# Reordering inside the steps of two attentions, with the mask made in the second prologue

**Profiler page.** How to read it: one execution, slowest core, us unless ns; L and a number is a source line. 1 busy time by engine, 2 the same in 40 slices (tenths; PEclk the granted TensorE clock), 3 DMA queues, 4 the chain that set the end, 5 groups by cost and what they waited for, 6 DMA issues and landing times.

```text
span 1034.3 us, 21962 instructions
## 1 busy us (share of the span) xinstructions
PE 905.6 (88%) x8517; PEld 799.3 (77%) x8517; DVE 666.1 (64%) x1398; ACT 479.9 (46%) x798; POOL 351.9 (34%) x262
## 2 busy tenths in 40 slices
PE   3689876759989999999858799877899999999997
PEld 3577765647889999999846678765788888888886
DVE  5666556456557777777665645644966666666666
ACT  2544443644327767776535565475222322223222
POOL 3132222204745888888531201110112122221210
PEclk9799898988999999999968999998999999999998
DMA  7109410001545888888550000100000000100002
GB/s 209 50 2 247 114 67 2 3 0 42 194 147 165 240 222 226 230 232 231 120 151 22 22 2 3 48 12 7 16 16 31 15 30 15 30 15 30 15 0 82
DMA packets 46115, 85.48 MB, mean 83 GB/s; under 512 B 6240, under 2 KB 33120, under 8 KB 45920
## 3 DMA queue, kind: packets, MB, share of 16 engines
q0 software_dynamic: 14784, 46.44, 16.3%
q1 hardware_dynamic: 31264, 38.09, 12.3%
HBM read 63.73 MB, written 20.79 MB: 82 GB/s over the span
## 4 chain that ended last, share of the span: by engine, by line
PE 59%; DVE 11%; issue 10%; ACT 7%; POOL 7%; DMA 5%; SPq 0%; DVEq 0%; POOLq 0%; ACTq 0%
PE bank L1261 31%; PE bank L1297 9%; PE bank L1457 4%; PE bank L1463 3%; PE bank L1356 3%; PE bank L1498 2%; POOL summed L430 2%; POOL sorted_x L411 2%; PE bank L1430 2%; DMA summed<-y_sb,tile_to 2%; ACT prob L641 2%; POOL w_raw L394 2%; PE bank L1508 2%; DMA w_raw<-in_fw,w_idx 1%; DVE xT_lo L800 1%
## 5 line engine op out<-in xcount | busy, mean ns | idle before, releaser
L369 POOL TENSOR_TENSOR w_hi<-w_raw,zero_col 128x768 fp32r<-128x768 f32 (+1 forms) x20 | 31.9, 1595 | 348.1 <-PE bank L1297 244.3
L1261 PE MATMUL bank<-xT_hi,w_hi 128*128 128x512 f32 x352 | 141.3, 401 | 5.2 <-DVE hid L993 3.0
L1261 PE MATMUL bank<-xT_lo,w_hi 128*128 128x512 f32 x352 | 140.8, 400 | 0.0
L1261 PE MATMUL bank<-xT_hi,w_lo 128*128 128x512 f32 x352 | 140.7, 400 | 0.0
L980 DVE SCALAR_TENSOR_TENSOR xres<-bank,gate,xres 128x256 f32<-128x256 f32 x320 | 132.7, 475 | 1.2 <-PE bank L1297 1.2
L590 ACT ACTIVATE act_sb<-bank 128x512 f32<-128x512 f32 x88 | 52.6, 598 | 171.0 <-PE bank L1261 171.0
L993 DVE TENSOR_TENSOR hid<-bank,act_sb 128x512 f32<-128x512 f32 x88 | 60.8, 691 | 109.4 <-ACT act_sb L590 109.1
L1261 PE MATMUL bank<-xsT_hi,w_hi 128*128 128x256 f32 x368 | 106.3, 289 | 2.2 <-DVE xsT_lo L947 1.5
L430 POOL DMA_INDIRECT summed<-y_sb,tile_to x46 | 98.6, 2143 | 26.7 <-issue 12.3
L1297 PE MATMUL bank<-w_hi,hid_hi 128*128 128x256 f32 x352 | 100.1, 284 | 5.4 <-DVE hid_lo L1001 5.3
L1261 PE MATMUL bank<-xsT_hi,w_lo 128*128 128x256 f32 x368 | 103.4, 281 | 0.0
(11 more groups left out here) (199 smaller groups left out, 2270.6 us busy)
## 6 DMA issues: line engine op xcount, KB each, us to landing
w_raw<-in_fw SPq DMA_DIRECT2D x18, 384.0 KB, 3.0
sorted_x<-empty_row SPq DMA_DIRECT2D x2, 2967.0 KB, 19.9
xs<-sorted_x SPq DMA_DIRECT2D x23, 258.0 KB, 3.2
ctx_raw<-in_ctxT SPq DMA_DIRECT2D x8, 512.0 KB, 4.3
summed<-empty_row SPq DMA_DIRECT2D x1, 2304.0 KB, 26.5
xres<-in_x SPq DMA_DIRECT2D x4, 512.0 KB, 7.4
aw_raw<-in_aw SPq DMA_DIRECT2D x8, 256.0 KB, 3.6
xn_all<-summed SPq DMA_DIRECT2D x4, 512.0 KB, 5.6
```

The lines of the kernel that those rows point to most:

```text
L369: nc.gpsimd.tensor_tensor(w_hi[par][:, 0:W], raw, zero_col[:].to_broadcast([P, W]), ALU.subtract).then_inc(f["w_hi"], 1)
L1261: last = nc.tensor.matmul(dst, lh, rh, start=(i == 0), stop=(i == len(pairs) - 1))
```

**Timings so far.**

| what | before |
|---|---|
| median of 3 runs | 1038.68 us (1035.95 to 1040.98) |
| the profiled execution | 1036.05 us, span 1034.3 us |
| busy: TensorE, VectorE, ScalarE, GpSimd | 88%, 64%, 46%, 34% |
| first attention, prologue and steps, 0 to 205 us | TensorE busy 149.2 of 205 us |
| end of its tail, router and shared experts' start, 205 to 250 us | TensorE busy 32.5 of 45 us |
| 250 to 490 us (experts) | TensorE busy 235.6 of 240 us |
| 540 to 715 us (second attention) | TensorE busy 147.8 of 175 us |
| 715 us to the end (second experts) | TensorE busy 306.6 of 319 us |

**Computes.**

```python
x = x + _L0_xattn_ref(_layernorm(x), ctx_1024, ctx_1024, ...)
x = x + _L0_ffn_ref(_layernorm(x), ...)          # 8 experts, 2 chosen, one shared
x = x + _L1_xattn_ref(_layernorm(x), ctx_1024, mask_BxS2_ff1, ...)
x = x + _L1_ffn_ref(_layernorm(x), ...)          # 16 experts, 4 chosen, 2 shared

# inside an attention (L1; L0 rotates q and k and has no mask)
q = (query @ Wq.T + bq) * scaling
k = key @ Wk.T + bk
v = key @ Wv.T + bv
scores = jnp.einsum('bhtd,bhsd->bhts', qh, kh) + add_mask
out = jnp.einsum('bhts,bhsd->bhtd', jax.nn.softmax(scores, axis=-1), vh)
return out @ Wo.T + bo

def _layernorm(x, axis=-1, eps=1e-05):
    m = jnp.mean(x, axis=axis, keepdims=True)
    v = jnp.var(x, axis=axis, keepdims=True)
    return (x - m) / jnp.sqrt(v + eps)
```

**Change tried.** Nothing is computed otherwise; instructions move in the engines' lists. The mask row gets a place of its own under `xT_hi`, is loaded when the first layer's shared expert is done, and `first_constants` moves from step 11 of the first attention to the prologue of the second. In both prologues the order of statistics, scales, builds and banks for turned rows is changed. In the steps, the next layernorm's statistics move from the ends of steps 11 (two blocks) and 14 to the heads of steps 10, 11 and 14; the query halves of the first attention, and `normal`, move from the ends of ScalarE's steps to the heads; the second attention's last two row blocks are added, measured and square-rooted in its prologue; and the router products of TensorE's last step come behind its projection. In the diff below a "..." stands between hunks.

```diff
...
         xres = sb(ctx, "xres", [P, B, D], F32)
+        early = ExitStack()
+        mask_f = sb(early, "mask_f", [P, TOK], F32)
+        early.close()
         xT_hi = sb(ctx, "xT_hi", [P, KT, TOK], F32R)
...
         xn = sb(at, "xn", [P, 2, BLK, D], F32)
-        mask_f = at_gap[:, 16:16 + TOK]
         aw_raw = sb(at, "aw_raw", [P, 2, KT * D], F32)
...
         s_set = sem("s_set")
+        s_mask = sem("s_mask")
         s_vset = sem("s_vset")
...
                 return ((4, 5), (2, 3), (4, 5), (6, 5))[n][k]
-            if n < 2 + (m == 0):
-                return 6 + k if m or n == 2 else 2 * n + k
-            return 4 + k
+            if m == n == 0:
+                return k
+            return (6 if (m, n) in ((0, 2), (2, 0), (2, 1)) else 4) + k
 
...
             def later_constants():
-                sp.dma_start(mask_f, maskrow.to_broadcast([P, TOK])).then_inc(s_in, 16)
                 sp.dma_start(mask_col[:], maskrow.rearrange("o (b t) -> (o t) b", t=S),
...
                     tile_x(0, 1)
+                    sp.wait_ge(f["acc"], STEPS * BLK)
+                    sp.dma_start(mask_f[:], maskrow.to_broadcast([P, TOK])).then_inc(s_mask, 16)
                     with sp.Fori(0, PAIRS - 1) as pair:
...
                     if b == 1 and l == 0:
-                        pool.wait_ge(s_in, 16 * 10)
+                        pool.wait_ge(s_in, 16 * 9)
                     if b in (1, 3, 5, 10):
...
                 for t in range(BLK):
-                    dst = xn_all[:, BLK * n + t, 0:D] if m == 1 else xn[:, n % 2, t, :]
+                    dst = xn_all[:, BLK * n + t, 0:D] if m % 2 else xn[:, n % 2, t, :]
                     nc.scalar.activation(dst, xres[:, BLK * n + t, :], ACT.Identity, bias=shift[:, n, t:t + 1],
...
                     for b in range(B + 2):
+                        made, before = build_at(l, b), build_at(l, b - 1) if b else None
                         if b >= 2:
                             output_high(b - 2)
+                        for item in before[1:] if before and l == 0 else ():
+                            if item in (Q0, Q1):
+                                unit_out(before[0], item)
+                        if b == 5:
+                            normal(2 * l, 3)
+                        if l == 1 and b == 1:
+                            normal(2, 2)
+                        if b in (14, 15, B):
+                            normal(2 * l + 1, b - 14)
                         if b < B:
...
                             low_copy(b + 1)
-                        made, before = build_at(l, b), build_at(l, b - 1) if b else None
-                        for item in before[1:] if before and l == 0 else ():
-                            if item in (Q0, Q1):
-                                unit_out(before[0], item)
                         for item in made[1:] if made and l == 1 else ():
...
                             high(2 * l, made[0])
-                        if l == 0 and b == 4:
-                            normal(0, 3)
-                        if l == 1 and b in (1, 4):
-                            deviation(2, 2 + b // 4)
-                        if l == 1 and b in (2, 6):
-                            normal(2, 2 + b // 4)
                         if b in ((2, 5), (2, 6))[l]:
...
                             deviation(2 * l + 1, 1)
-                        if b in (13, 14):
-                            if l == 0:
-                                act.wait_ge(s_vset, 3)
-                            normal(2 * l + 1, b - 13)
-                        if b == 15:
+                        if b == 14:
                             deviation(2 * l + 1, 2)
...
                             high(2 * l + 1, 0)
-                            normal(2 * l + 1, 2)
                             high(2 * l + 1, 1)
...
                     high(0, 0)
-                    for n in range(1, NBLK):
-                        deviation(0, n)
+                    deviation(0, 1)
                     normal(0, 1)
                     weights_high(range(2, NW))
-                    normal(0, 2)
                     high(0, 1)
...
                         unit_out(0, item)
+                    deviation(0, 2)
+                    deviation(0, 3)
+                    normal(0, 2)
                     high(0, 2)
...
                     weights_high(range(KV_WEIGHTS))
-                    act.wait_ge(s_vset, 3)
                     weights_high(range(KV_WEIGHTS, NW))
...
                     normal(2, 0)
+                    act.wait_ge(s_vset, 3)
                     high(2, 0)
...
                     high(2, 1)
+                    deviation(2, 2)
+                    deviation(2, 3)
                 attend()
...
             def first_constants():
-                dve.wait_ge(s_in, 16 * 10)
-                nc.vector.tensor_scalar(mask_b[:], mask_f, 1.0, -BIG, ALU.not_equal, ALU.mult).then_inc(s_vset, 1)
+                dve.wait_ge(s_in, 16 * 9)
+                dve.wait_ge(s_mask, 16)
+                nc.vector.tensor_scalar(mask_b[:], mask_f[:], 1.0, -BIG, ALU.not_equal, ALU.mult).then_inc(s_vset, 1)
                 nc.vector.tensor_scalar(mask_col[:], mask_col[:], 1.0, -BIG, ALU.not_equal, ALU.mult).then_inc(s_vset, 1)
...
                             lowest(b + 1)
-                        if l == 1 and b in (2, 5):
-                            scales(2, 2 + b // 4)
+                        if b in (10, 11, 14):
+                            next_statistics((10, 11, 14).index(b))
                         if b == 13:
...
                             scales(2 * l + 1, 1)
+                        if b == 15:
+                            scales(2 * l + 1, 2)
                         made = build_at(l, b)
...
                             made_item(made[0], made[1])
-                        if b == B:
-                            scales(2 * l + 1, 2)
                         if b >= 2:
...
                             low(2 * l, build_at(l, b)[0])
-                        if l == 1 and b in (0, 2):
-                            tiles_back(2 + b // 2)
-                            statistics(2, 2 + b // 2)
-                        if l == 0 and b == 11:
-                            first_constants()
-                        if b == 11:
-                            next_statistics(0)
-                            next_statistics(1)
-                        if b == 14:
-                            next_statistics(2)
                         if b == B:
...
                 if l == 0:
-                    for n in range(2):
-                        dve.wait_ge(s_x[n], 16)
-                        statistics(0, n)
-                        if n == 0:
-                            scales(0, 0)
+                    dve.wait_ge(s_x[0], 16)
+                    statistics(0, 0)
+                    scales(0, 0)
                     weights_low(range(2))
...
                     picks()
-                    pick_rows()
+                    dve.wait_ge(s_x[1], 16)
+                    statistics(0, 1)
                     dve.wait_ge(s_first, 16 * 3)
-                    for item in (K0, K1):
+                    unit_build(0, K0)
+                    scales(0, 1)
+                    for item in (K1, Q0, Q1):
                         unit_build(0, item)
+                    low(0, 1)
                     for n in range(2, NBLK):
...
                         statistics(0, n)
-                    for n in range(1, NBLK):
-                        scales(0, n)
-                    for item in (Q0, Q1):
-                        unit_build(0, item)
-                    low(0, 1)
                     weights_low(range(2, NW))
                     lowest(0)
+                    for n in range(2, NBLK):
+                        scales(0, n)
+                    pick_rows()
                     for item in (V0, V1):
...
                     weights_low(range(KV_WEIGHTS))
+                    first_constants()
                     pick_rows()
...
                     tiles_back(1)
-                    low(2, 0)
                     statistics(2, 1)
+                    low(2, 0)
                     scales(2, 1)
-                    for item in (Q0, Q1):
-                        unit_build(0, item)
+                    tiles_back(2)
+                    statistics(2, 2)
+                    unit_build(0, Q0)
+                    tiles_back(3)
+                    statistics(2, 3)
                     lowest(0)
                     low(2, 1)
+                    scales(2, 2)
+                    scales(2, 3)
                     lowest(1)
...
                 for t in range(BLK):
-                    src = xn_all[:, BLK * n + t, 0:D] if m == 1 else xn[:, n % 2, t, :]
+                    src = xn_all[:, BLK * n + t, 0:D] if m % 2 else xn[:, n % 2, t, :]
                     last = nc.tensor.transpose(bank[ln_bank(m, n, k)][:, P * t:P * (t + 1)],
...
                                 rows_turned(2 * l + 1, 0, k)
```

(31 more changed lines are left out.)

**After the run.** The kernel now needs 2.7% less time.

The kernel after takes 1010.04 us (median of 10 runs, 1007.64 to 1013.79), the kernel before 1039.17 us in the same series (10 runs, 1032.01 to 1043.19). The ratio is 0.9732, 95% interval 0.9706 to 0.9758: about 28 us less. The forecast was 1020 us, with 1011 to 1031 as its range.

The account below looks back on a forecast made before the run. TensorE was taken as the long engine, with gains only from gaps in prologues and single steps: -7 -1.5 -3 -4 -4 -3 -0.5 +1 +3 = -19 us, 1038.7 to 1019.7. Predicted 1020 us, range 1011 to 1031.

Parts of the forecast that it names:

- Step 11 of the first attention: First attention: moving the mask and spreading two blocks' statistics shrinks TensorE's 6.35 us gap to 0.9 and spares slow products, -7 us.
- The query halves: First attention: moved from behind the exponentials to the step head, where ScalarE waits anyway, -3 us over three uses.
- The second attention's first steps: Second attention's early steps: a square-root table load, its return load and two residual additions with statistics leave the loop, -4 us.
- Later statistics in the second attention: Second attention's later steps: moving the next layernorm's statistics gains, -3 us.
- The third statistics of the first attention: First attention: third statistics placed ahead of the output instead of behind the residual, -1.5 us.
- The first prologue: First attention's prologue: keys and queries built ahead of the statistics of blocks 2 and 3, scores some 4 us earlier.
- The tails: Ends of both attentions: the new order gains, -0.5 us together.
- The mask in the second prologue: Second attention's prologue: mask plus copy just fill VectorE's wait for the tile sums, charged +1 us.
- The reserve of +3 us for new head work: New work at step heads and an extra table load may give back 3 us.

**Why the prediction was right in direction and too small in size.**

The forecast was 19 us faster, to 1020 us, from the gaps in single steps and prologues. The kernel went from 1039.17 to 1010.04 us, 28 to 29 us faster, just below the forecast's lower bound of 1011 us.

**The main cause.** In each step the transposed scores wait for the low part of an earlier batch's turned output, which ScalarE and VectorE split. Work that VectorE or ScalarE did at a step's end, behind the residual or the exponentials, stood ahead of that split and held TensorE up. The change takes four pieces of such work away from there, and by the medians these four are the whole gain: with the mask and two statistics back at the end of step 11, the query halves back behind the exponentials, and the second attention's last two row blocks back in its steps, the kernel took 1038.13 us, ratio 1.0010 (0.9986 to 1.0033) to the kernel before. Beside them the new first prologue and the third statistics gain 2.5 and 1.6 us in the trace and the new first tail loses 2.4, which the medians do not resolve.

**Step 11 of the first attention, forecast -7 us.** Right in mechanism, somewhat small. With both mask and statistics back there the kernel took 1023.7 us, and the first attention lost 8.9 us; between steps 11 and 13 the kernel before and after differ by 8.5 us. About 2.1 us of that are products at a low clock behind the stand (2.4 us in the run with both put back): from 169 to 175 us the kernel before had a granted clock of 0.58, near the lower of the two levels (1.2 of 2.4 GHz), after TensorE had been busy 0.04 us in 6.2; the kernel after has 1.00 from 150 to 160 us. What the forecast took wrongly is the mask's own length. Its 3.56 us were 1.22 us of work held up by GpSimd. Made one step later, at the head or at the end of the step, it took 1.22 us and cost nothing (1009.18 and 1011.0 us). Leaving the first attention was not needed to save its time; leaving the end of step 11 was, where GpSimd's split held it up by some 2.3 us and VectorE's wait was only 0.26 us.

**The query halves, forecast -3 us over three uses.** This step failed, by size. The forecast priced them by their 2.44 us on the chain and did not follow what stood behind them on ScalarE: turned rows and the output's high part, and through these the next transposed scores, which then run slow. The steps from 6 to 11 became 7.0 us shorter. Of these 1.4 us are not the halves' but TensorE's clock in step 6: it was granted at 0.72 in the kernel before and at 1.00 after, and kernels that do not differ there show either. With the halves alone put back the first attention lost 9.9 us, in two of the three places, of which 2.8 us are such low clock in steps 6 and 10, ahead of the halves. So they are worth 5.6 to 7 us, about twice the forecast. At the head of the step they end about when the exponentials can start. The median of that run, 1015.04 us, is 5.0 us above the changed kernel's, with overlapping intervals; the size in the steps rests on single traces.

**The second attention's first steps, forecast -4 us.** Failed by size as well: 7.9 us from step 0 to step 5, and 8.5 us were lost there in the run with all four parts put back. The forecast counted one table load for the square root, with its return load; there were two. In steps 1 and 4 a table load of 1.28 us and the square root of 0.3 us stood ahead of the output's high part on ScalarE (the return loads came behind it and hid in idle time), and in step 2 an addition of 1.22 us with statistics of 1.7 us stood on VectorE ahead of its low part. The step from the transposed scores of step 2 to those of step 3 took 12.97 us before and 9.34 us after: TensorE stood 2.5 us, and the products ahead of that had a granted clock of 0.72 (572 to 578 us), against 1.00 after. The step from 4 to 5 took 1.6 us longer before. From the chain and VectorE's timeline of the kernel before:

```profile
582.63 2.52 issue
...
601.65 1.63 issue
```

```profile
581.80 1.22 DVE L969 TENSOR_TENSOR xres<-xn_all,xres 128x1024 f32<-128x1024 f32 x1
583.05 1.41 DVE L784 BATCH_NORM_STATS2 stats<-xres 128x6 f32<-128x256 f32 x4
```

The Trainium skill, page "ScalarE: Activation LUTs", section "What ACT_TABLE_LOAD costs", gives about 1.28 us for the load and 1.38 us more for a drain. The trace agrees with the first; it shows no drain, as the load starts 0.02 us after the instruction before it ends, and the square root 0.01 us after the load.

**Later statistics in the second attention, forecast -3 us.** 4.2 us from step 11 to step 15; with two of them back at step 11, 4.1 us came back in one trace and 2.7 us in another. The third statistics of the first attention, forecast -1.5 us, stand against 1.6 us between steps 13 and 15.

**The first prologue, forecast -4 us.** It gained 2.5 us (2.6 to 3.8 us in the other traces with this prologue). Keys and queries are built ahead of the later statistics as forecast, but these and the low parts of the weights, 4.4 us, now stand behind the queries and ahead of the values' products on the chain, until 34.0 us.

**The tails, forecast -0.5 us.** Wrong in sign. From step 15's transposed scores to the router's choice the first attention takes 36.8 us instead of 34.4. The normalisation of 1.96 us at the head of step 16 stands on the chain ahead of the output copy, which was done first before. The second tail, with the experts behind it, gives back 0.6 us. No run changed the tails alone, so the cause is read from the chain, not shown by a run.

**The mask in the second prologue, forecast +1 us.** It cost nothing. From the load of the tile sums to the first transposed scores it is 28.2 us with the mask there and 28.2 us without it (with the mask at the head of step 12), and 27.7 us before. It was held up to 4.83 us there, but in idle time; in the run without it the copy behind it is held up instead, for 4.67 us. The load of the mask row among the experts shows no cost either: 296.0 us from the router's choice to the load of the sums, before and after, in a stretch that varies by up to 2.7 us between runs.

**The reserve of +3 us for new head work.** Outside the tail it was not needed: every step from 6 to 15 is as long as before or shorter.

In the two traces the gains are 2.5 us in the first prologue, 7.0, 8.5 and 1.6 us in steps 6 to 11, 11 to 13 and 13 to 15 of the first attention, and 7.9 and 4.2 us in steps 0 to 5 and 11 to 15 of the second, together 31.7; 2.8 us are lost between the attentions and 0.6 behind the second, which leaves the 28.4 us between the spans. The forecast had most of the places right, and was too low by half for the query halves and the second attention's first steps.

**What to carry to other kernels.**

In a loop where engines hand short work to each other, the price of a side job is not its length but its length less the idle time at its place, plus what it holds up behind it; find the one small operation that releases the next long product and keep side jobs out of the slot ahead of it. Price a job on an in-order engine by following its next instructions to the releaser, and allow for slow products behind a stand of TensorE: behind stands of 2 to 6 us they cost 1.4 to 2.5 us here, or nothing. Before a difference between two traces is given to an edit, compare the granted clock in the same step of both. Before moving an operation that seems long, see what GpSimd does during it: it may be short one step later.

**What the runs showed of the hardware.**

- The same conversion of 128x2048 float32 to bfloat16 on VectorE took 1.22 us in two places, 3.55 us beside GpSimd's split and 4.83 us beside GpSimd's fill of `v_full`. In each long case it ended 1.1 us after the GpSimd instruction (split to 156.43, mask to 157.52; fill to 507.92, mask to 508.99). So it did not run slowly: it stood until GpSimd was done. A copy of 128x512 took 0.42 us alone and 4.65 us beside that fill. The statistics and reductions were not stretched beside the split (1.40 and 2.48 us with and without it). The Trainium skill, page "SBUF — State Buffer", section "SBUF: two separate sides", calls the pair of ports that VectorE and GpSimd share an exclusive lock, held for a whole instruction, with the loser fully blocked; the traces agree. The Trainium skill, page "VectorE: DVE Perf Modes", section "The perf-mode tier table", gives 1227 ns for a float32 copy or scalar operation of this size, and 1.22 us is what was measured alone.
- TensorE's clock fell behind a stand of 6.4 us (0.58 in the 6 us after it) and behind one of 2.7 us (0.68 from 157 to 167 us), but not behind one of 3.2 us in the run with the mask alone at step 11, where the granted clock was 1.00 from 158 to 166 us. A stand's length alone did not tell. Behind one and the same stand of 2.2 us, ahead of the transposed scores of step 6, the granted clock was 0.72 in six of nine traces and 1.00 in three. Six of the nine kernels are the same up to there but for the mask row's load; three of them took 7.8 us for that step and three 9.2 to 9.4 us. Why they differ stays open.
- Unchanged steps have the same length to about 0.1 us where the granted clock is the same, while the stretch from the first router's choice to the load of the sums varied from 295.2 to 297.9 us, though nothing but the mask row's load differs there: for one step of a loop the marks of single traces are the finer measure, at equal granted clock, and for the whole the median.
